# A graph network's last stage: the sum over gathered slots, in one place or in three

## The diff under test

The piece `sums` becomes three pieces, one for each chunk. The last keeps the old piece's step in all four tables, and the first two stand one to four steps ahead of it. VectorE and ScalarE have no work in the new pieces.

```diff
+        SUM_PARTS = ("sums0", "sums1", "sums")
+
-        ALONE = dict(sums=12, turn=14, layer=16, norm=18, spread=20, cols=22, gate=25, soft=27, wrow=29, bias=31)
-        EARLY = dict(sums=2, turn=4, layer=6, norm=8, spread=10, cols=12, gate=14, soft=16, wrow=18, bias=20)
-        FIRST = dict(sums=2, turn=4, layer=5, norm=6, spread=7, cols=9, gate=11, soft=12, wrow=14, bias=15)
-        SECOND = dict(sums=8, turn=10, layer=11, norm=12, spread=13, cols=15, gate=17, soft=18, wrow=20, bias=21)
+        ALONE = dict(sums0=8, sums1=10, sums=12, turn=14, layer=16, norm=18, spread=20, cols=22, gate=25, soft=27, wrow=29, bias=31)
+        EARLY = dict(sums0=0, sums1=1, sums=2, turn=4, layer=6, norm=8, spread=10, cols=12, gate=14, soft=16, wrow=18, bias=20)
+        FIRST = dict(sums0=0, sums1=1, sums=2, turn=4, layer=5, norm=6, spread=7, cols=9, gate=11, soft=12, wrow=14, bias=15)
+        SECOND = dict(sums0=5, sums1=7, sums=8, turn=10, layer=11, norm=12, spread=13, cols=15, gate=17, soft=18, wrow=20, bias=21)
...
-                    if what == "sums":
-                        pe.wait_ge(pf3["masks_ready"], t + 1)
-                        if t >= 1:
-                            pe.wait_ge(pf3["acc_read"], t)
-                        for c, (j0, j1) in enumerate(CHUNKS):
-                            pe.wait_ge(got[b][c], 16 * (j1 - j0) * (t // 2 + 1))
-                            for j in range(j0, j1):
-                                m = pe.matmul(acc[0:PT, :], OH16[b][:, j, :], rows_of(t, j), start=(j == 0),
-                                              stop=(j == SLOTS - 1))
-                            m.then_inc(pf3["sums_done"], 1)
+                    if what in SUM_PARTS:
+                        c = SUM_PARTS.index(what)
+                        j0, j1 = CHUNKS[c]
+                        if c == 0:
+                            pe.wait_ge(pf3["masks_ready"], t + 1)
+                            if t >= 1:
+                                pe.wait_ge(pf3["acc_read"], t)
+                        pe.wait_ge(got[b][c], 16 * (j1 - j0) * (t // 2 + 1))
+                        for j in range(j0, j1):
+                            m = pe.matmul(acc[0:PT, :], OH16[b][:, j, :], rows_of(t, j), start=(j == 0),
+                                          stop=(j == SLOTS - 1))
+                        m.then_inc(pf3["sums_done"], 1)
```

## The program it belongs to

```python
# graph layer: sum over the edges that arrive at a node
agg = jax.ops.segment_sum(h[src], dst, num_segments=N)
h = agg * jax.lax.rsqrt(deg_in)[:, None]
h = jax.nn.relu(h @ W + b)
h = h / jnp.maximum(jnp.linalg.norm(h, axis=1, keepdims=True), EPS)
...
# experts: 8, all of them for every node, weighted
feat = jnp.mean(x, axis=0)
w = jax.nn.softmax(feat @ Wr + br, axis=-1)
h = jax.nn.relu(_bn(jnp.einsum('bfd,edh->bfeh', x, W1) + b1, g1, be1, m1, v1))
h = jax.nn.relu(_bn(jnp.einsum('bfeh,ehk->bfek', h, W2) + b2, g2, be2, m2, v2))
y = jnp.einsum('bfeh,ehd->bfed', h, Wo) + bo
return jnp.einsum('bfed,fe->bfd', y, w)
```

## The kernel as it stood

| | |
|---|---|
| time, median of 3 runs | 1822.84 us (1822.16 to 1824.75) |
| the profiled execution's own time | 1821.33 us |
| its span | 1819.5 us |
| TensorE busy (share of the span) | 1451.0 us (80%) |
| VectorE, ScalarE, GpSimd busy | 863.6, 654.3, 1001.0 us |
| mean granted clock of TensorE | 0.907 |
| the 25 tiles' masked sums (L1951) | 425 matmuls, from 1097.9 to 1731.7 us |

### Its profile

How to read it: one execution, slowest core, us unless ns; L and a number is a source line. 1 busy time by engine, 2 the same in 40 slices (tenths; PEclk the granted TensorE clock), 3 DMA queues, 4 the chain that set the end, 5 groups by cost and what they waited for, 6 DMA issues and landing times. The chain is left out here.

```text
span 1819.5 us, 23305 instructions
## 1 busy us (share of the span) xinstructions
PE 1451.0 (80%) x7144; PEld 1133.9 (62%) x7145; DVE 863.6 (47%) x2259; ACT 654.3 (36%) x1303; POOL 1001.0 (55%) x993
## 2 busy tenths in 40 slices
PE   0992688888888888805777724999999999999997
PEld 0551566666666666504555513887788888888886
DVE  6763566666566666323444442434533434443331
ACT  0221344444444444401111101554544444443442
POOL 3003777777777777112333347767777667666400
PEclk9999988888888888858888875999999999999999
DMA  4014777755555554144443313333333233333200
GB/s 133 29 36 116 210 207 208 209 162 162 163 163 162 162 160 137 53 104 164 150 153 127 119 47 110 105 102 93 104 108 101 86 98 107 91 91 93 61 10 13
DMA packets 109852, 214.23 MB, mean 118 GB/s; under 512 B 34709, under 2 KB 69257, under 8 KB 109584
## 3 DMA queue, kind: packets, MB, share of 16 engines
q0 software_dynamic: 55248, 134.88, 25.6%
q1 hardware_dynamic: 47328, 70.92, 13.0%
q10 hardware_dynamic: 7168, 7.08, 1.2%
HBM read 177.81 MB, written 36.82 MB: 118 GB/s over the span
## 5 line engine op out<-in xcount | busy, mean ns | idle before, releaser
L762 POOL DMA_INDIRECT G<-table,src_all x425 | 410.1, 965 | 145.7 <-issue 125.3
L1878 POOL DMA_INDIRECT Wd<-table,src_all x204 | 224.7, 1101 | 103.7 <-issue 60.1
L1878 POOL DMA_INDIRECT G<-table,src_all x221 | 221.6, 1003 | 78.1 <-issue 72.3
L873 PE MATMUL bank<-G,OH 128*125 128x261 f32 x900 | 215.1, 389 | 9.9 <-DVE G L985 9.9
L1911 ACT ACTIVATE h<-bank,bns 128x250 f32<-128x250 f32 (+1 forms) x240 | 112.8, 521 | 230.7 <-PE bank L2002 230.7
L2002 PE MATMUL bank<-xF,L 128*128 128x250 f32 (+1 forms) x960 | 194.0, 345 | 1.0 <-ACT h L1911 1.0
L873 PEld LDWEIGHTS bank<-G,OH 128*125 128x125 f32 x900 | 167.1, 190 | 43.5 <-DVE G L985 10.2
L2024 PE MATMUL bank<-L,h 128*125 128x256 f32 x800 | 193.2, 380 | 0.0
L2013 PE MATMUL bank<-h,L 128*128 128x250 f32 (+1 forms) x960 | 192.3, 343 | 0.0
L2002 PEld LDWEIGHTS bank<-xF,L 128*128 128x128 f32 x960 | 163.3, 194 | 20.3 <-issue 3.7
L2013 PEld LDWEIGHTS bank<-h,L 128*128 128x128 f32 x960 | 160.0, 192 | 15.1 <-issue 1.7
(11 more groups left out here) (279 smaller groups left out, 2051.8 us busy)
## 6 DMA issues: line engine op xcount, KB each, us to landing
rbuf<-sorted_rows SPq DMA_DIRECT2D x30, 642.0 KB, 4.0
dst_row<-dst SPq DMA_DIRECT2D x25, 531.2 KB
G<-table,src_all POOLq DMA_INDIRECT x646, 2.8
Wd<-in_L_ffn_Wd_dram SPq DMA_DIRECT2D x8, 1024.0 KB, 18.0
sorted_rows<-pads SPq DMA_DIRECT2D x8, 642.0 KB, 8.7
L<-in_L_ffn_W_dram ACTq DMA_DIRECT2D x16, 256.0 KB, 3.1
Wd<-table,src_all POOLq DMA_INDIRECT x204, 2.8
table<-XH SPq DMA_DIRECT2D x25, 127.0 KB
```

Of the source, the lines that this page charges most:

```text
L762: pool.indirect_dma_start(Gs[b][:, j, 0:TW], None, table0, bass.IndirectOffsetOnAxis(src_all[:, d, j:j + 1], 0))\
L873: m = pe.matmul(acc[0:PT, 0:TW + 1], OHs[b][0:rows_of, j, PW:MW], Gs[b][0:rows_of, j, 0:TW + 1], start=(j == 0), stop=(j == ALL - 1))
L1878: pool.indirect_dma_start(rows_of(t, j), None, table1, bass.IndirectOffsetOnAxis(src_all[:, t, j:j + 1], 0))\
```

## A guess before measuring

The prediction took TensorE to bound the kernel where the change acts; closing holes of 1.45 + 0.89 = 2.3 us (0.13%), with no loss against it, gave 1820.5 us, with a range of 1817.5 to 1823.5 us.

## On the chip

The edit hardly moved the run time (+0.34%).

The kernel became slower: 1830.04 us (median; 1828.03 to 1831.55) against 1824.01 us of the kernel before, measured beside it. The ratio is 1.0034 with a 95% interval of 1.0021 to 1.0047, so 6.0 us were lost, where 2.3 us had been forecast as a gain.

A forecast was written before the change was run, and what follows sets the result against it.

The forecast's parts named there:

- TensorE bounds the stage: Last stage: TensorE is busy 199.90 of 200 us at full clock with an in-order queue, so only its holes can be won.
- What follows the sum is no earlier: After the sum: the last part stands where the whole sum stood, so turn, layer and norm come no earlier.
- there is no loss against the gain: Last stage: 17 matmuls stay 17 at 3.83 us a tile, waits and semaphores stay as many; no loss was set against 2.3 us.
- Two holes close: TensorE's 1.45 us idle at tile 5's column turn and 0.89 us wait at tile 8's third part vanish: 2.3 us less.
- as estimated (3.5): GpSimd's gather that began at 1228.59 us would start about 3.5 us sooner, from the two products ahead of the sum.
- GpSimd's wait for buffers shrinks: GpSimd's 43.6 us wait shrinks as five slots come free sooner, but off the path, since gathers run ahead of TensorE.
- The way to the slower side: TensorE reaches first slots before gathers land; 0.89 us for each of 20 paired tiles costs 17.8 us, giving 1840.6; slower: chance 0.08.

## Looking back

### Why the prediction was wrong

The main cause of the loss: the change put the first five matmuls of the sum for a pair's second tile one step ahead of TensorE's last product for the pair before. That product ends the pair, and only then does SyncE, whose queue stores finished tiles and loads new rows, load `x2t`, the rows that a later tile adds in `norm`; the column turn, TensorE's transpose of the normalised tile `xn`, needs `norm`. From product to turn this chain took some 10.5 us (9.9 to 11.4 us over the eight pairs after the change). Before, TensorE's own work between the two took 10.50 us and so covered it almost to the end; with five matmuls, 1.08 us, taken out, 9.42 us are left and the turn waits. Over eight pairs the turns came 8.6 us later behind their last products, and the last stage, from the first masked sum to the end in one profiled execution of each kernel, grew by 6.1 us. With that one part put back behind the product the stage took 719.6 us, against 727.7 with the change and 721.6 before; with that one part moved and nothing else it took 730.5. With the change as it is and each `x2t` load issued one pair earlier it took 718.7 us and all eight holes were gone.

- *TensorE bounds the stage, so only its holes can be won.* Half right, and the half that was missing decided. The busy time of 199.90 us in 200 said that TensorE did not idle; it did not say how near some other chain was to making it idle. The Trainium skill, page "Perfetto Trace Analysis", section "Identifying the Most-Contended Engine", states that matmul busy time is not a good measure of how close a kernel is to roofline, because pipelined instructions look smaller in the trace. In this trace it misleads too, though to the other side: one column turn began 1.99 us after the start of a product that takes 1.73 us from start to start when nothing waits, and of these 0.26 us the rows leave only 0.10 us idle, since the product is recorded with 1.89 us.
- *What follows the sum is no earlier, and there is no loss against the gain.* This is the step that failed: the loss was put at nothing, and five matmuls moved one step too far made it 8.6 us of delay. The forecast looked at what the sum waits for and what waits for the sum, and not at what waits while the sum runs. VectorE's eight waits for `x2t`, 39.3 us in all, stood in the list of waits before. They cost nothing while TensorE was busy; part of what kept it busy was the work that was moved.
- *Two holes close: 1.45 us at tile 5's column turn, and 0.89 us for the last gathers of tile 8.* Right in mechanism and nearly in size: the first closed, the second shrank to 0.27 us. With the one harmful part put back behind the product the stage was 2.0 us shorter than before, against the 2.3 us forecast. GpSimd's gather for tile 6 began at 1226.07 us instead of 1228.59; as the stage itself started 1.1 us later in that execution, it came 3.6 us sooner, as estimated (3.5). The second hole did not close all the same: the last of tile 8's gathers was issued at 1295.75 us instead of 1299.06, but the products that wait for them began only 1.48 us sooner (1300.38 against 1301.86). Why these gathers landed later behind their issue no run shows.
- *GpSimd's wait for buffers shrinks from 43.6 us.* Not with the change, where it became 47.9 us while TensorE itself lost time. With each `x2t` load issued one pair earlier it did shrink: 37.8 us with the sum in three parts, against 45.2 us with the sum in one place.
- *The way to the slower side, with a chance of 0.08: TensorE reaches slots whose gathers have not landed.* The kernel did come out slower, but not in this way, so that the right side was named is luck. TensorE's wait for gathers went from 44.1 to 43.5 us. The chance was too low, because only one way there had been looked for.

### What to carry to other kernels

Before moving work on a saturated in-order engine, look at what other engines and loads wait for during that work: a wait that costs nothing may be free only because this very work covers it. Find the instruction that starts that wait's chain, and keep the moved work behind it, or cut the chain: with each load issued one pair earlier, and so no longer behind the store of the pair that had just ended, the same change took 4.3 us less than the kernel before (ratio 0.9974, 0.9957 to 0.9992; the stage itself shows 2.9 us of it).

### What the runs showed of the hardware

Parting a sum's 17 f16 matmuls between f32 products cost TensorE no time at the place looked at: after the change the parts of 5, 5 and 7 took 1.08, 1.08 and 1.51 us to the start of what followed, 3.67 us together, and the 17 in one place before took the same (1460.29 to 1463.96).

The load of `x2t` (125 KB, behind a store in the same queue, with gathers in flight) took 5.17 us (after) and 5.27 us (before) from its issue to its landing in the two chains around 1460 us. The Trainium skill, page "DMA: Bandwidth & Descriptors", section "Anatomy of one DMA — SWDGE (gpsimd) path", fits 2.0 us plus the bytes at 436 GB/s for a transfer that GpSimd issues, which as an estimate would be 2.3 us; for this queue and this traffic the measurement decides. No run here parts the store's share from that of the gathers.
